# Attention: GpSimd's side work moved between steps, and score matmuls that use whole 64-row tiles

## What was changed

The scores' matmuls contract over 64 rows where they had 50, with the two rows of the maxima moved from rows 48 and 49 to rows 62 and 63 of their tile. The first pass contracts over 62 rows where it had 48. The rows between are zeros in `q_st`, written once at the start by GpSimd, and -1 in `k_st`, as they were. GpSimd's pieces get tables of their own, most of them in steps 4 to 7, which have no diagonal block; the residual rows are added in four parts where there were two.

```diff
--- before.py
+++ after.py
@@ -36,7 +36,8 @@
 TERMS_Q = (0, 0, 1)
 TERMS_K = (0, 1, 0)
 KROWS = len(TERMS_Q) * D1
-MROWS = KROWS + 2
+MROWS = 64
+UROWS = MROWS - 2
 VW = 32
 
 
@@ -263,10 +264,18 @@
 
 SCALE_PIECES = 16
 SCALED = 12
-PIECES_AT = (0, 1, 1, 1, 2, 2, 2, 2, 1, 1, 1, 2)
-BIAS_AT = ((2, 8), (2, 9), (2, 10), (2, 11))
-ROWS_AT = ((0, 6), (0, 8))
-assert sum(PIECES_AT) == SCALE_PIECES and len(PIECES_AT) == NSTEP
+F_AT = {(1, n): k for n, k in enumerate((1, 1, 1, 1, 3, 3, 3, 3))}
+X_AT = {(3, 4): 3, (3, 5): 3, (3, 6): 3, (3, 7): 2, (0, 2): 1, (0, 4): 2, (0, 5): 2}
+BIAS_AT = {(2, 5): (0,), (2, 6): (1,), (2, 7): (2, 3)}
+ROWS_AT = {(0, 6): (0, 1), (0, 8): (2,), (0, 9): (3,)}
+assert sum(F_AT.values()) == sum(X_AT.values()) == SCALE_PIECES
+
+
+def pieces_at(plan, at):
+
+    place = lambda at: ((at[0] - 1) % G1, at[1])
+    before = sum(k for other, k in plan.items() if place(other) < place(at))
+    return range(before, before + plan.get(at, 0))
 
 
 UNIT_AT = ((5, 1), (3, 0), (2, 0), (0, 0), (5, 0), (4, 0), (1, 0), (4, 1), (7, 1), (7, 0), (6, 1), (6, 0))
@@ -374,6 +383,7 @@
         b_p = sb("a_b_p", [P, C])
         gate_bp = sb("a_gate_bp", [P, 1, C])
         ident = sb("a_ident", [P, P])
+        q_blank = plain("a_q_blank")
         ident_h = sb("a_ident_h", [P, 2, P], BF16)
         mask_ts = sb("a_mask_ts", [P, 2, P], BF16)
         mod_in = sb("a_mod_in", [P, 2, C])
@@ -537,7 +547,7 @@
                 sp.wait_ge(max_taken.sem, max_taken.at(a, g + 1))
                 for r in range(2):
                     for j in range(2):
-                        sp.dma_start(q_st[64 * r + KROWS + j:64 * r + KROWS + j + 1, 2 * g:2 * g + 2, :]
+                        sp.dma_start(q_st[64 * r + UROWS + j:64 * r + UROWS + j + 1, 2 * g:2 * g + 2, :]
                                      .rearrange("j p (b t) -> j (p b) t", t=P).bitcast(F32),
                                      m_part[2 * TB * r:2 * TB * (r + 1), j, :].bitcast(F32))\
                           .then_inc(max_loaded[g].sem, 16)
@@ -582,6 +592,7 @@
 
             store_parts(0, 0)
             store_parts(1, 0)
+            sp.wait_ge(q_blank, 2)
             load_stacks(0, 0)
             load_x(1, 1)
             store_parts(2, 0)
@@ -627,6 +638,10 @@
                     pool.wait_ge(const_made, 9 + 2 * r + (0 if m is ident_h else 1))
                     pool.affine_select(out=m[rows, :, :], in_=m[rows, :, :], compare_op=op, fill=fill, base=0,
                                        pattern=[[64, 2], [-1, P]], channel_multiplier=1).then_inc(const_made, 1)
+            pool.wait_ge(const_made, 13)
+            pool.memset(q_st[32:64, :, :].bitcast(F32), 0.0).then_inc(q_blank, 1)
+            pool.wait_ge(q_blank, 1)
+            pool.memset(q_st[96:128, :, :].bitcast(F32), 0.0).then_inc(q_blank, 1)
             pool.wait_ge(w_loaded, 16 * (NW + 4))
 
             def modulate(dst, src, name, shift, scale, scaled, done, k, a):
@@ -676,13 +691,13 @@
                 if q == 3:
                     ins.then_inc(biased.sem, 1)
 
-            def add_rows(p, i):
+            def add_rows(q, i):
                 pool.wait_ge(biased.sem, biased.at(i, 1))
-                pool.wait_ge(gated.sem, gated.at(i, 2 * p + 2))
-                for q in range(2):
-                    ts = slice(4 * p + 2 * q, 4 * p + 2 * q + 2)
-                    ins = pool.tensor_tensor(x1[:, ts, :], x1[:, ts, :], f_t[:, ts, :], ALU.add)
-                ins.then_inc(x1_done.sem, 1)
+                pool.wait_ge(gated.sem, gated.at(i, 2 * (q // 2) + 2))
+                ts = slice(2 * q, 2 * q + 2)
+                ins = pool.tensor_tensor(x1[:, ts, :], x1[:, ts, :], f_t[:, ts, :], ALU.add)
+                if q % 2:
+                    ins.then_inc(x1_done.sem, 1)
 
             def program(mode, i):
                 if mode == "lead":
@@ -692,18 +707,20 @@
                     for n in range(NSTEP):
                         if n in DIAGONALS:
                             clear_future(g, n, a)
-                        before = sum(PIECES_AT[:n])
-                        for k in range(before, before + PIECES_AT[n]):
-                            if g == 1 and i > 0:
+                        if i > 0:
+                            for k in pieces_at(F_AT, (g, n)):
                                 modulate_f(k, i - 1)
-                            if g == 3 and mode == "body":
+                        if mode != "lead":
+                            for q in BIAS_AT.get((g, n), ()):
+                                add_bias(q, i)
+                        if mode == "body":
+                            for k in pieces_at(X_AT, (g, n)):
                                 modulate_x(k, i + 2)
-                        if (g, n) in BIAS_AT:
-                            add_bias(BIAS_AT.index((g, n)), i)
-                        if mode == "body" and (g, n) in ROWS_AT:
-                            add_rows(ROWS_AT.index((g, n)), i)
+                            for q in ROWS_AT.get((g, n), ()):
+                                add_rows(q, i)
                 if mode == "closing":
-                    add_rows(0, i)
+                    for q in range(2):
+                        add_rows(q, i)
                     rows, shape = f_t[:, END:TB, :], [P, TB - END, C]
                     pool.wait_ge(end_scaled, 1)
                     pool.tensor_tensor(rows, rows, modb[:, 2:3, :].broadcast_to(shape), ALU.mult)\
@@ -913,7 +930,7 @@
                     cols = min(512, (t + 1) * P - 512 * piece)
                     diagonal = piece == t // 4
                     for r in range(2):
-                        rows = slice(64 * r, 64 * r + KROWS)
+                        rows = slice(64 * r, 64 * r + UROWS)
                         mm = pe.matmul(slot[:, 512 * r:512 * r + cols], q_st[rows, 2 * g + pair, t * P:(t + 1) * P],
                                        k_st[rows, 2 * g + pair, 512 * piece:512 * piece + cols],
                                        start=True, stop=not diagonal)
```

## The program it belongs to

```python
mod = (silu(c) @ wmod).reshape(8, 6, 1, 256)          # sa, ca, ga, sb, cb, gb
h = layernorm(x) * (1 + ca) + sa                       # x: 8 x 1024 x 256
q, k, v = heads(h @ W + b)                             # 16 heads of 16
att = softmax(where(causal, q @ k.T / sqrt(16), -inf)) # 1024 x 1024 per head
x = x + ga * ((att @ v) @ Wp + bp)
h = layernorm(x) * (1 + cb) + sb
x = x + gb * ffn(h)   # two layers of local attention and gated MLP, a later stage of the program
```

## Baseline

| | |
|---|---|
| median of three runs | 4243.48 us (4224.47 to 4245.86) |
| profiled execution | 4219.14 us, span 4217.4 us |
| mean granted TensorE clock | 0.938 |
| PE (TensorE matmuls) busy | 3790.9 us, 90% of the span |
| VectorE busy | 3088.6 us, 73% |
| ScalarE busy | 2613.4 us, 62% |
| GpSimd busy | 2105.5 us, 50% |

### Its profile

The page is one execution under the profiler, slowest core; times in us unless marked ns, Lnnn a source line. Parts: engine busy times, 40 slices in busy tenths (PEclk is TensorE's granted clock), DMA queues, the critical chain, the costliest instruction groups (busy, mean ns, idle before and its releaser), DMA issues.

```text
span 4217.4 us, 84635 instructions
## 1 busy us (share of the span) xinstructions
PE 3790.9 (90%) x31022; PEld 2881.4 (68%) x31022; DVE 3088.6 (73%) x7229; ACT 2613.4 (62%) x5759; POOL 2105.5 (50%) x2082
## 2 busy tenths in 40 slices
PE   4888898888988748999999999999999999999997
PEld 2344545444444337888888888888888888888886
DVE  5677666766677447778777787778788788888884
ACT  1455445544555426777777777777777777777774
POOL 1244444434444324555555555555565666656664
PEclk6889879978899769999999999999999999999998
DMA  5334243442443011000000000011000000000000
GB/s 130 86 66 123 59 100 74 90 121 61 100 98 77 25 61 37 17 17 19 15 20 17 17 19 16 19 35 44 29 26 22 26 23 28 26 23 25 23 24 21
DMA packets 146009, 195.72 MB, mean 46 GB/s; under 512 B 21596, under 2 KB 119608, under 8 KB 145600
## 3 DMA queue, kind: packets, MB, share of 16 engines
q1 hardware_dynamic: 145600, 190.31, 18.0%
HBM read 113.66 MB, written 67.16 MB: 43 GB/s over the span
## 4 chain that ended last, share of the span: by engine, by line
PE 24%; DVE 14%; ACT 12%; DMA 8%; issue 5%; POOL 1%; DVEq 0%; POOLq 0%; SPq 0%; ACTq 0%
PE b_bank_m L1948 10%; DMA b_hs<-b_fr 7%; PE b_bank_p L1948 5%; ACT b_e L1828 4%; DVE b_e L2176 3%; PE b_bank_et L2013 2%; DVE b_qk_rot L2145 2%; PE b_bank_t L1948 2%; ACT L1871 2%; DVE b_rot L2149 2%; PE b_bank_ot L2028 2%; PE b_bank_s L2002 1%; ACT b_e_t L1838 1%; DVE b_ag L2240 1%; ACT b_ag L1863 1%
## 5 line engine op out<-in xcount | busy, mean ns | idle before, releaser
L763 ACT ACTIVATE a_e_t<-a_ring 128x1024 f32<-128x1024 f32 (+3 forms) x768 | 610.6, 809 | 585.1 <-PE a_ring L941 580.2
L1084 DVE TENSOR_REDUCE a_mx<-a_ring 128x2 f32<-128x1024 f32 (+3 forms) x768 | 724.3, 956 | 274.7 <-PE a_ring L904 130.8
L1716 POOL TENSOR_TENSOR b_e<-b_e,b_share 128x512 f32<-128x512 f32 (+1 forms) x512 | 506.0, 991 | 802.8 <-DVE b_share L2184 802.6
L1828 ACT ACTIVATE b_e<-b_e,b_bias 128x256 f32<-128x256 f32 (+1 forms) x1024 | 494.4, 487 | 163.9 <-DVE b_bias L2176 162.8
L664 POOL TENSOR_SCALAR_AFFINE_SELECT a_e_t<-a_e_t 128x256 f32<-128x256 f32 x512 | 205.4, 407 | 720.6 <-ACT a_e_t L763 717.5
L2176 DVE CUSTOM_DVE_ANT_0 b_e<-b_bank_s,b_mask,b_inv 128x256 f32<-128x256 f32 (+1 forms) x1024 | 415.6, 460 | 33.3 <-PE b_bank_s L2002 33.3
L1701 POOL TENSOR_TENSOR b_qk_rot<-b_qk_rot,b_rot 128x512 f32<-128x512 f32 x256 | 352.4, 1386 | 129.8 <-DVE b_rot L2149 129.8
L941 PE MATMUL a_ring<-a_q_st,a_k_st 50*128 50x512 f32 (+3 forms) x1536 | 364.5, 474 | 49.5 <-DVE a_mx L1084 21.2
L1838 ACT ACTIVATE b_e_t<-b_bank_et 128x512 f32<-128x512 f32 (+1 forms) x512 | 287.3, 561 | 184.4 <-PE b_bank_et L2013 184.3
L917 PE MATMUL a_ring<-a_k_st,a_q_st 48*128 48x512 f32 (+3 forms) x1536 | 323.7, 419 | 83.5 <-ACT a_e_t L763 48.3
L958 PE MATMUL a_outp<-a_e_t,a_v_t 128*32 128x512 f32 (+3 forms) x3072 | 370.3, 557 | 30.5 <-POOL a_e_t L664 17.9
(11 more groups left out here) (235 smaller groups left out, 11117.4 us busy)
## 6 DMA issues: line engine op xcount, KB each, us to landing
a_q_st<-a_parts_q SPq DMA_DIRECT2D x192, 128.0 KB, 4.7
a_k_st<-a_parts_k SPq DMA_DIRECT2D x192, 128.0 KB, 7.5
a_parts_q<-a_qk_p SPq DMA_DIRECT2D x16, 1024.0 KB, 7.7
a_parts_k<-a_qk_p SPq DMA_DIRECT2D x16, 1024.0 KB, 9.6
b_fl<-f_rows SPq DMA_DIRECT2D x64, 256.0 KB, 4.2
a_xl<-in_L_attn_x SPq DMA_DIRECT2D x9, 1024.0 KB, 5.2
a_x<-in_L_attn_x SPq DMA_DIRECT2D x8, 1024.0 KB, 9.1
x_rows<-a_x SPq DMA_DIRECT2D x8, 1024.0 KB, 4.6
```

Of the source, the lines that this page charges most:

```text
L763: act.activation(e_t[:, step % 2, 2 * pair:2 * pair + 2, 0:cols], slot[:, :].rearrange("p (h t) -> p h t", h=2)[:, :, 0:cols], ACT.Exp).th ...
L1084: dve.reduce_max(mx[:, g % 2, :, pair, piece, t:t + 1], slot[:, :].rearrange("p (r c) -> p r c", r=2)[:, :, 0:cols], AX.X)\
L1716: pool.tensor_tensor(weights, weights, share[:, h % SPS, 2 * j:2 * j + 2].unsqueeze(2) .broadcast_to([P, 2, 2 * WIN - lo]), ALU.mult).then ...
L1828: ins = act.activation(weights, weights, ACT.Exp, scale=-1.0, bias=bias[:, h % SPS, at:at + 1], accum_out=total[:, h % SPS, at:at + 1])
```

## A guess before measuring

The prediction took TensorE's matmuls, at a lowered clock, to carry the attention stage's time. From 4243 us it took 65 for the clock and 9 for GpSimd's order: 4169, given as 4168 us, range 4120 to 4240.

## Measured

Run time went down by 1.6%.

The changed kernel takes 4165.33 us (median, 4163.79 to 4177.68); the kernel before takes 4237.73 us in the runs taken with it. The ratio is 0.9838, with a 95% interval of 0.9804 to 0.9873. The profiled span fell from 4217.4 to 4165.1 us.

The account below looks back on a forecast made before the run.

Parts of the forecast that it names:

- The main cause is the clock, and the rows hold it up: Attention stage: granted clock averages 0.84 to 0.94 as matmuls use 48 or 50 of 64 rows; filling them may raise it.
- An idle TensorE isn't what lowers the clock: Attention's low-clock stretches: TensorE busy 23.66 of 25 us, against 22.35 at full clock, so idleness isn't the cause.
- the clock term: Attention's five windows: 216 us at 1.2 GHz times a loss factor of 0.30, so 65 us to gain.
- The zero fill runs beside the loads: Start of the kernel: the zero fills run beside the loads, with no cost counted in the sum.
- GpSimd's order gives at most 17.9 us, more likely half: Attention stage: reordering returns at most the 17.9 us TensorE waited on cleared blocks, more likely half; 9 us counted.
- The strongest way to the other side: Attention stage: rows don't count for the clock, bunched pieces delay the second half's first clear; 4255 us, slower given 0.06.

## Looking back

### Why the prediction was right, and which of its terms were not

**The main cause is the clock, and the rows hold it up: right.** The forecast said that the clock falls because scores and first pass use 48 or 50 rows of each 64-row half, and that filling them would keep it at 2.4 GHz. With the rows alone changed, the kernel took 4169.2 us against 4230.3, and the granted clock over 600 us of attention went from 0.84, 0.87 and 0.89 to 0.98, 0.98 and 0.97. Taking rows away did the reverse: with 34 rows in the first pass where there were 48, the same columns and fewer products, the kernel took 4293.8 us, 63 us more, and its clock was 0.903 to 0.916 in place of 0.932 to 0.940. With only the scores filled it took 4193.8 us, in between. The Trainium skill, in "TensorE: Matmul & The Clock Gate", section "What's actually happening", says that activity releases the throttle; these runs agree if the rows of the array in use are part of that activity.

**An idle TensorE isn't what lowers the clock: wrong.** The forecast read this from the low stretches, where TensorE was busy 23.66 of 25 us at clock 0.63, against 22.35 us at full clock. Inside a low stretch that share is high because the matmuls take longer there, so it says nothing on what brought the clock down. Just ahead of long low stretches stand waits of TensorE: of 0.87 to 1.6 us at the start of a turn's fourth group of heads, and of up to 0.8 us at some starts of the third. The rows decide whether the clock holds through such a place. With 48 and 50 rows it fell behind the waits of the fourth group in some turns and not in others. With the rows filled, waits of 1.14 to 1.58 us stood there in seven turns, and it fell behind none of them. With GpSimd's bias rows and f pieces moved away from these places and the rows left as they were, the kernel took 4182.4 us, 45 us less.

**The size of the clock term: near, and the factor too.** The forecast took the 216 us of low clock in five windows of 200 us and a loss of 0.30 us for each, 65 us. It took all of the low clock in those windows to go and counted none outside them. In fact about 68 us were left in them, and of the 383 us in the whole stage 186 us went. The stage gained 65.1 us between its first transpose and its end, which is 0.35 us for each. Thirteen executions of the kernel before show nearly the same price with no change at all: at a mean clock of 0.943 it took 4209.6 us, at 0.923 it took 4259.4 us, so that 169 us more of low clock cost 50 us, 0.29 us for each. The rows alone gained 61 us between first transpose and end in the profiled executions. By the medians they gained 61 us while paying for the fill, whose cost was 13 to 16 us on the full change, so the term is 61 us by the profiles and 74 to 77 us by the medians, against the 65 us forecast.

**The zero fill runs beside the loads: wrong.** It was priced at nothing. GpSimd's two fills of 6.95 us fall on VectorE's eight normalising steps, which took 17.44 us where they had taken 3.91 us, and the first transpose slid from 51.4 to 64.3 us. With the fills begun after VectorE was done, the kernel took 4149.5 us, 15.8 us less than the change by the medians and 13 us by the ratios. The section "SBUF: two separate sides" of "SBUF — State Buffer" in the Trainium skill says that GpSimd's instructions and some kinds of VectorE's share a port pair under an exclusive lock: whichever starts first has it for its whole instruction, and the other is fully blocked. The trace agrees: two of the eight steps took 7.09 us, each the length of a fill, not a part of it.

**GpSimd's order gives at most 17.9 us, more likely half: wrong when it acts alone; on top of the rows, 4 to 12 us.** The order alone took the kernel to 4184.4 us, 46 us less. The forecast priced only the sum of the waits on cleared blocks, and not what a wait does to a clock that is near falling. Two waits of TensorE stand near the start of long low stretches: up to 1.6 us behind a VectorE step that a bias piece of GpSimd held up, and 0.8 us behind clears that two pieces of f held up. The stretches at 1.2 GHz lasted 17 to 38 us (read in windows of 3 us). That the second of these waits brings the clock down is argued and not shown, as in one turn the clock was down ahead of it; what is shown is that both kinds of pieces matter. Moving the bias rows alone gave 15 to 17 us, and moving bias rows and f pieces gave 45 us; moving the x pieces alone gave nothing (ratio 1.0013). With the rows filled the waits at the fourth group no longer tip the clock, and order and rows don't add: the change has both and took 4165.3 us, against 4169.2 us for the rows alone, each beside its own runs of before. The two ratios, 0.9838 and 0.9866, differ by 0.28 per cent, 12 us, and the two medians by 4 us; the intervals overlap, so it is not shown that the order adds anything on top.

**The strongest way to the other side did not come.** It was 4255 us, with rows that don't count and pieces bunched three to a step that delay a clear. Three pieces to a step delayed no clear enough to matter; TensorE's waits on cleared blocks fell from 17.9 to 12.1 us with the change.

In sum, 65 + 9 was forecast, and about 74 to 77 for the rows' clock, less 13 to 16 for the fill, with 4 to 12 for the order on top, was measured by the medians. That the total came within 3 us is in part luck: a cost was left out, and the clock term, by the medians, was too small by about as much.

### What to carry to other kernels

Where TensorE's clock is low although the engine is busy, look at how many rows its matmuls use: rows of zeros cost no columns here, and they alone brought 1.3 per cent. While the rows are few, a wait of about a microsecond can be followed by 17 to 38 us at half clock, each costing about 0.3 us, so look at what stands just ahead of each fall of the clock, and not only at the sum of waits: with 12 us of two kinds of wait gone the kernel was 45 us faster. Don't read from a high busy share at low clock that waits play no part. Set a GpSimd fill where VectorE waits anyway; where it stood cost 13 to 16 us.

### What the runs showed of the hardware that was not expected

- Less work made the kernel slower: 14 of 48 rows fewer in the first pass, same columns, plus 63 us, clock 0.903 to 0.916 where before had 0.932 to 0.940.
- Each of two GpSimd fills of 32 partitions (6.95 us) held a VectorE step with one input tensor from SBUF for 7.09 us, while a two-input step of VectorE over 2,048 columns took 2.29 us beside the fill of `k_st` and 2.29 us with GpSimd idle.
- Beside a GpSimd addition with two inputs, a VectorE step on eight elements per partition took 1.22 us where it takes 0.17 us, in all seven turns of the kernel before that have it.
- Waits of 0.8 and 1.6 us of TensorE stood ahead of stretches at 1.2 GHz of 17 to 38 us, but not every such wait was followed by one, and one such stretch began with no wait above 0.58 us in the 4 us ahead. Behind a wait of 1.28 us, with transposes of 128 rows right after it, the clock was back in less than 10 us. The kernel before spreads widely (4209.6 to 4259.4 us in thirteen executions), and the change with the late fill lies within 2.2 us in four.
